# Two transformer layers on one core: three stage seams reordered, and the routed blocks' upper products two blocks ahead of the lower ones

### What is the reference?

```python
def reference(x, ...):                          # x: 16 x 256 x 128, f32; 4096 tokens of 128 channels
    x = layernorm(x + L0_attn(x))               # local attention, 16 heads; then a 128-512-128 gelu MLP
    x = layernorm(x + L0_ffn(x))                # 8 experts, every token through each, times its gate:
        # logits = x @ gate.T; kth = the (tokens*6)-th smallest of all logits
        # gates = logits * (logits >= kth); h = gelu_tanh(x @ w1[e].T + b1[e])
        # out = sum over e of gates[e] * (h @ w2[e].T + b2[e])
    x = layernorm(x + L1_attn(x))               # 4 local heads (window 128), 12 causal linear heads
    x = layernorm(x + L1_ffn(x))                # top 2 of 8 experts for each token:
        # scores = softmax(x @ gate_w), top 2, normalised
        # y = gelu(x @ w1[e] + b1[e]) @ w2[e] + b2[e]; out = sum of score * y
    return x
```

### What was edited?

In the dense stage, VectorE takes the MLP jobs' logits out one step earlier, at the end of step s-1 instead of the start of step s; in steps 3 to 8 both remainders of a job are written in the same step; and from step 69 (`CLOSING`) on the remaining remainders go ahead of the folds, two folds go ahead of a chunk's scaling, and TensorE transposes that chunk behind its down product instead of ahead of it. In the second attention, the engines no longer wait at the start for all buffers to be cleared, but each where it first needs one, and GpSimd clears in another order. In the routed blocks, `hidden` of block b+2 instead of b+1 goes ahead of `down(b)`, the transposes of block b+4 follow `down(b)` instead of block b+3's going ahead of it, and `hh` and `hl` have three buffers.

```diff
+CLOSING = JOBS - 1 - LEAD
...
+            def whole_low(s):
+                return M_JOBS <= s + LEAD + 3 and s - 1 < M_JOBS
+
             for s in range(BEGIN, END):
-                c = s - 3
-                if 0 <= c < M_JOBS:
-                    left_full(dve, "logits", c)
-                    ins = dve.tensor_copy(keep["logits"][:, tiles(c), :],
-                                          PB[:, 0:4 * E].rearrange("p (a e) -> p a e", a=4))
-                    ins.then_inc(s_["pb_free"], 1)
...
-                if 0 <= s + LEAD - 1 < JOBS:
+                if 0 <= s + LEAD - 1 < JOBS and s <= CLOSING and not whole_low(s - 1):
                     low(s + LEAD - 1, 1)
...
-                elif is_pair(s - 1):
+                elif is_pair(s - 1) and s <= CLOSING:
                     fold(s - 1)
+                if s == CLOSING:
+                    low(s + LEAD, 0)
+                    low(s + LEAD, 1)
+                    fold(s)
                 post = ("post", s - 1) if 0 <= s - 1 < M_JOBS else ("epost", ended[s]) if s in ended else None
...
-                if 0 <= s + LEAD < JOBS:
+                if 0 <= s + LEAD < JOBS and s < CLOSING:
                     low(s + LEAD, 0)
+                if s == CLOSING:
+                    fold(s + 1)
+                    fold(s + 2)
...
+                if whole_low(s):
+                    low(s + LEAD, 1)
+                c = s - 2
+                if 0 <= c < M_JOBS:
+                    left_full(dve, "logits", c)
+                    ins = dve.tensor_copy(keep["logits"][:, tiles(c), :],
+                                          PB[:, 0:4 * E].rearrange("p (a e) -> p a e", a=4))
+                    ins.then_inc(s_["pb_free"], 1)
...
-                if s in ended:
-                    e = ended[s]
-                    pe.wait_ge(s_["pb_free"], left[("epost", e)])
-                    pe.wait_ge(s_["acc_done"], sorted(ended).index(s) + 1)
-                    turned(PB, "pb_full", lambda a: acc[:, e, a * P:(a + 1) * P])
+                if s in ended and s != CLOSING:
+                    turned_sum(s)
...
                 if 0 <= s < JOBS:
                     down(s)
+                if s in ended and s == CLOSING:
+                    turned_sum(s)
```

The second attention (the waits for cleared buffers), and the routed blocks:

```diff
-        def ready(eng):
-            eng.wait_ge(keep["att_in"], 16 * 5)
-            eng.wait_ge(s["cleared"], 6)
+        CLEARED_VALUES, CLEARED_PAD, CLEARED_ALL = 5, 6, 7
...
-            ready(act)
+            act.wait_ge(keep["att_in"], 16 * 5)
...
                 if what == "features":
+                    if n == 0:
+                        act.wait_ge(s["cleared"], CLEARED_VALUES)
...
-            ready(pe)
+            pe.wait_ge(keep["att_in"], 16 * 5)
...
         def halves(b):
-            p = b % 2
+            h, p = hf[b % 2], b % 3
...
-                wait(dve, s["y_full"], b - 1)
+                wait(dve, s["y_full"], b - 2)
...
         halves(0)
+        halves(1)
         table_counts(dve, 1)
         for b in range(NBLK):
-            if b + 1 < NBLK:
-                halves(b + 1)
             if b + 2 < NBLK:
+                halves(b + 2)
                 target(b + 2)
...
-        down(0)
-        for b in range(1, NBLK):
+        for b in range(NBLK):
...
-            if b + 1 < NBLK:
-                hidden(b + 1)
-            if b + 3 < NBLK:
-                turned(b + 3)
+            if b + 2 < NBLK:
+                hidden(b + 2)
             if b == MORE:
                 pe.wait_ge(s["bias_done"], 2)
             down(b)
+            if b + 4 < NBLK:
+                turned(b + 4)
```

More of the change, by code:

```diff
@@ L939, in fold @@
                         sums.link(ins)
+            def whole_low(s):
+                return M_JOBS <= s + LEAD + 3 and s - 1 < M_JOBS
             closed = 0
             for s in range(BEGIN, END):
-                c = s - 3
-                if 0 <= c < M_JOBS:
-                    left_full(dve, "logits", c)
-                    ins = dve.tensor_copy(keep["logits"][:, tiles(c), :],
-                                          PB[:, 0:4 * E].rearrange("p (a e) -> p a e", a=4))
-                    ins.then_inc(s_["pb_free"], 1)
-                    if c == M_JOBS - 1:
-                        dve.wait_ge(s_["pb_free"], left[("logits", c)] + 1)
                 c = s + LEAD + 2
@@ L1002, in _ @@
                         ins.then_inc(s_["var0_done"], 1) if a == 3 else first.inc(ins)
+                if whole_low(s):
[6 more added lines that the diff above has]
+                    ins.then_inc(s_["pb_free"], 1)
+                    if c == M_JOBS - 1:
+                        dve.wait_ge(s_["pb_free"], left[("logits", c)] + 1)
                 if post:
@@ L1023, in _ @@
                 if raw_pair(s) is not None:
+                    assert s < CLOSING
                     fold(raw_pair(s))
@@ L1062, in turned, with turned_sum @@
                 ins.then_inc(s_[full], 1)
+            def turned_sum(s):
+                e = ended[s]
+                pe.wait_ge(s_["pb_free"], left[("epost", e)])
+                pe.wait_ge(s_["acc_done"], sorted(ended).index(s) + 1)
+                turned(PB, "pb_full", lambda a: acc[:, e, a * P:(a + 1) * P])
             for s in range(BEGIN, END):
@@ L1189, in blocks_1 @@
     hf = [m.sb(f"hf{p}", [P, FB, BLOCK]) for p in range(2)]
-    hh = [m.sb(f"hh{p}", [P, FB, BLOCK], F16) for p in range(2)]
-    hl = [m.sb(f"hl{p}", [P, FB, BLOCK], F16) for p in range(2)]
+    hh = [m.sb(f"hh{p}", [P, FB, BLOCK], F16) for p in range(3)]
+    hl = [m.sb(f"hl{p}", [P, FB, BLOCK], F16) for p in range(3)]
     which = m.sb("which", [P, 2, 2])
@@ L1338, in scalar @@
         hidden(0)
+        hidden(1)
+        act.wait_ge(s["gt_full"], 1)
+        act.activation(gts[:], GT, ACT.Copy).then_inc(s["gt_done"], 1)
+        turned(3)
         for b in range(NBLK):
@@ L1341, in scalar @@
                 biases(1)
-            if b + 1 == EARLY:
+            if b + 2 == EARLY:
                 act.wait_ge(s["bias_done"], 2)
-            if b + 1 < NBLK:
-                hidden(b + 1)
-            if b == 0:
-                act.wait_ge(s["gt_full"], 1)
-                act.activation(gts[:], GT, ACT.Copy).then_inc(s["gt_done"], 1)
-            if b + 3 < NBLK:
-                turned(b + 3)
+            if b + 2 < NBLK:
+                hidden(b + 2)
             weighed(b)
+            if b + 4 < NBLK:
+                turned(b + 4)
         fetch(act, 1)
@@ L1437, in halves @@
                 dve.wait_ge(s["gelu_done"], 2 * b + i + 1)
-                wait(dve, s["y_full"], b - 1)
-                dve.tensor_copy(hh[p][:, f], hf[p][:, f]).then_inc(s["high_own"], 1)
+                wait(dve, s["y_full"], b - 2)
+                dve.tensor_copy(hh[p][:, f], h[:, f]).then_inc(s["high_own"], 1)
                 dve.wait_ge(s["high_own"], 2 * b + i + 1)
-                dve.tensor_tensor(hl[p][:, f], hf[p][:, f], hh[p][:, f], ALU.subtract).then_inc(s["lo_done"], 1)
+                dve.tensor_tensor(hl[p][:, f], h[:, f], hh[p][:, f], ALU.subtract).then_inc(s["lo_done"], 1)
         return target, halves
@@ L1518, in down @@
         def down(b):
-            p = b % 2
+            p = b % 3
             pe.wait_ge(s["lo_done"], 2 * b + 2)
@@ L1733, in _ @@
             for v in va:
[L1734 to L1737, removed]
+                ins = pool.memset(v[:], 0.0)
+            ins.then_inc(s["cleared"], 1)
             pool.wait_ge(s["cleared"], 1)
@@ L1742, in _ @@
             pool.memset(gv[:, :, GW:GW + 1], 1.0).then_inc(s["cleared"], 1)
+            pool.memset(mpad[:], 0.0).then_inc(s["cleared"], 1)
+            for v in ctxn:
+                pool.memset(v[:], 0.0)
             for w in words:
@@ L1745, in _ @@
             pool.memset(chosen[:, 4], 0.0).then_inc(s["cleared"], 1)
-            ready(pool)
+            pool.wait_ge(keep["att_in"], 16 * 5)
+            pool.wait_ge(s["cleared"], CLEARED_ALL)
             def step(what, n):
@@ L1846, in step @@
                 if what == "rows":
+                    if n == 0:
+                        act.wait_ge(s["cleared"], CLEARED_ALL)
                     act.wait_ge(s["xn_done"], n + 1)
@@ L1875, in _ @@
         def _(dve):
-            ready(dve)
+            dve.wait_ge(keep["att_in"], 16 * 5)
             def step(what, n):
@@ L1917, in step @@
                 if what == "pad":
+                    if n == 0:
+                        dve.wait_ge(s["cleared"], CLEARED_PAD)
                     dve.wait_ge(s["max_done"], n + 1)
@@ L1930, in step @@
                 if what == "divide" or what == "context" and n < NB - 1:
+                    if n == 0:
+                        dve.wait_ge(s["cleared"], CLEARED_ALL)
                     dve.wait_ge(s["ctx_full"], n + 1)
```

### Where does the old version spend its time?

How to read it: one execution, slowest core, us unless ns; L and a number is a source line. 1 busy time by engine, 2 the same in 40 slices (tenths; PEclk the granted TensorE clock), 3 DMA queues, 4 the chain that set the end, 5 groups by cost and what they waited for, 6 DMA issues and landing times. The chain is left out here.

```text
span 1067.2 us, 28947 instructions
## 1 busy us (share of the span) xinstructions
PE 943.8 (88%) x10222; PEld 605.5 (57%) x10222; DVE 860.5 (81%) x2328; ACT 756.9 (71%) x1476; POOL 403.4 (38%) x568
## 2 busy tenths in 40 slices
PE   5999999984888999999999999478888874899995
PEld 3888888862444444444444444146565653788862
DVE  4999988846888999878899999747888866888854
ACT  3666666646888888888888878147667653688854
POOL 4555555433443100000000000122478867666653
PEclk9999999986999999999999999869999985999998
DMA  8322222000001200032222222010011102232318
GB/s 275 125 105 105 104 104 105 25 2 20 1 21 60 71 1 1 19 96 79 70 76 74 73 75 79 2 46 29 31 52 48 57 27 69 79 84 82 86 48 217
DMA packets 61004, 72.60 MB, mean 68 GB/s; under 512 B 8874, under 2 KB 37804, under 8 KB 60864
## 3 DMA queue, kind: packets, MB, share of 16 engines
q1 hardware_dynamic: 50080, 59.36, 18.0%
q0 software_dynamic: 4544, 8.60, 2.4%
q10 hardware_dynamic: 6240, 2.79, 1.0%
HBM read 40.14 MB, written 31.49 MB: 67 GB/s over the span
## 5 line engine op out<-in xcount | busy, mean ns | idle before, releaser
L807 ACT ACTIVATE d__hf<-d__HB,dense__d 128x512 f32<-128x512 f32 x288 | 185.1, 680 | 40.4 <-PE d__HB L1033 39.3
L866 DVE TENSOR_TENSOR d__hl<-d__hf,d__hh 128x1024 f16<-128x1024 f32 x144 | 174.8, 1223 | 20.1 <-ACT d__hh L812 17.9
L812 ACT ACTIVATE d__hh<-d__hf 128x1024 f16<-128x1024 f32 x144 | 152.2, 1057 | 4.6
L780 POOL TENSOR_SCALAR d__rstd<-d__mv 128x4 f32<-128x4 f32 x16 | 14.9, 934 | 361.1 <-DVE d__mv L990 361.1
L1031 PE MATMUL d__YB<-d__hh,d__w2h 128*128 128x512 f16 x288 | 110.4, 383 | 4.7 <-DVE d__tmp L923 4.7
L1031 PE MATMUL d__HB<-d__xh,d__w1h 128*128 128x512 f16 x288 | 111.1, 386 | 0.1
L1032 PE MATMUL d__HB<-d__xl,d__w1h 128*128 128x512 f16 x288 | 110.9, 385 | 0.0
L1033 PE MATMUL d__HB<-d__xh,d__w1l 128*128 128x512 f16 x288 | 110.8, 385 | 0.0
L1032 PE MATMUL d__YB<-d__hl,d__w2h 128*128 128x512 f16 x288 | 110.7, 384 | 0.0
L1033 PE MATMUL d__YB<-d__hh,d__w2l 128*128 128x512 f16 x288 | 110.5, 384 | 0.0
L316 POOL TENSOR_SCALAR_AFFINE_SELECT a__pt<-a__pt 128x512 f32<-128x512 f32 x128 | 81.2, 657 | 74.3 <-ACT a__pt L364 74.2
(11 more groups left out here) (402 smaller groups left out, 2538.7 us busy)
## 6 DMA issues: line engine op xcount, KB each, us to landing
rows<-a__blank SPq DMA_DIRECT2D x72, 268.0 KB, 3.3
d__G<-gates SPq DMA_DIRECT2D x64, 256.0 KB, 3.1
c__xin<-rows SPq DMA_DIRECT2D x39, 134.0 KB, 2.3
dense__stage<-e_w SPq DMA_DIRECT2D x16, 256.0 KB, 3.1
b__stage<-e_w SPq DMA_DIRECT2D x32, 128.0 KB, 2.2
c__yb<-parts SPq DMA_DIRECT2D x8, 256.0 KB, 8.3
c__yb<-parts ACTq DMA_DIRECT2D x8, 256.0 KB, 9.2
out<-c__xo SPq DMA_DIRECT2D x8, 256.0 KB, 2.3
```

The source lines that it names most:

```text
L807: act.activation(hf[:, q, f], HB[:, f], gelu, scale=1.0 / WS, bias=b1[:, at:at + 1]).then_inc(s_["h_free"], 1)
L812: act.activation(hh[:, j % (LEAD + 1), f - 1:f + 1], hf[:, q, f - 1:f + 1], ACT.Copy).then_inc(s_["hi_done"], 1)
L866: dve.tensor_tensor(hl[:, p, f], hf[:, q, f], hh[:, p, f], ALU.subtract).then_inc(s_["lo%d_done" % i], 1)
```

### What were the times without the change?

| what | value |
|---|---|
| median of 3 runs (lowest, highest) | 1070.25 us (1065.46, 1070.94) |
| the profiled execution | 1068.97 us, its span 1067.2 us |
| busy shares | TensorE 88%, VectorE 81%, ScalarE 71%, GpSimd 38% |
| L866 VectorE, remainder of the dense stage, 128x1024 | x144, mean 1223 ns |
| L1441 VectorE, remainder of the routed blocks, 128x512 | x78, mean 695 ns |
| L1287 GpSimd, scatters of the routed blocks | x78, mean 1038 ns |

### What was expected?

Each change was priced where its own wait ends last, with VectorE setting the pace at the dense stage's end and nearly full in the routed blocks; 4 + 2.2 + 2 + 1 = 9 from 1070.25 gave 1061 us, range 1055.5 to 1066.5.

### What happened to the run time?

The kernel needs nearly the same time, 0.31% less.

The whole change took 1066.53 us in the median of 20 runs (1060.98 to 1070.35), the kernel before 1070.16 us (1063.17 to 1074.04): a ratio of 0.9969, 95% interval 0.9954 to 0.9983. It is faster by some 3.3 us (the ratio; 3.6 by the medians), a third of what was forecast. Single runs of either kernel spread by 10 us, so the two profiles (span 1067.2 us before, 1063.4 after) are best read stretch by stretch.

The account below looks back on a forecast made before the run.

Parts of the forecast that it names:

- the routed blocks' order two ahead: Routed blocks: hidden two blocks ahead and no wait of the last down product for its halves, 1 us each, 2 together.
- The end of the dense stage: Dense stage's end: subtractions and accumulator freeing go first, so the last chunk's transposes and the chain behind come 4 us earlier.
- The waits for cleared buffers: Second attention's start: TensorE's first transposes need none of the cleared buffers, so about 2.2 us of waiting go.
- The MLP jobs: Dense jobs' first part: the subtraction moved ahead may give 1 to 2 us, the layer norm may take it back; counted 1.
- The start of the routed blocks: Routed blocks while VectorE builds the second table: order two ahead carries TensorE over part of its idle time, 1 us.
- the unlikely ways: Routed blocks: late table stalls TensorE, VectorE slows against GpSimd's scatters by 0.2 us a block; about 1078 us, slower 0.04.
- The end of the routed blocks: Routed blocks' end: the last down product no longer waits for its own halves, another 1 us.

### Why was the prediction wrong?

The forecast was 1061 us, a sum of 9 us over four places (its terms add to 9.2), and the time came out at 1066.5 us, 3.3 us under before. The main cause is that the routed blocks' order two ahead, booked as a gain of 2 us, is a loss: alone, with all else as before, it took 1073.88 us, 1.0027 times the kernel before (1.0006 to 1.0048). The changes to the dense stage and the second attention without it took 0.9939 times the time of before (0.9916 to 0.9962), on the chip where the whole change took 0.9973 (0.9951 to 0.9994).

- **The end of the dense stage, 4 us: right, a little low.** The subtractions and the freeing of the accumulator ahead of the layer norm let the last down product start after a wait of 1.13 us instead of 4.21. The stretch up to the last chunk's transposes took 331.5 and 332.3 us in the two profiles without the change and 326.7 to 326.9 in the six with it, 4.7 us less from the kernel before to the kernel after.
- **The waits for cleared buffers, 2.2 us: right.** The stretch from those transposes to the second attention's first ones fell from 9.5 us to 7.6 in the same six profiles. The two together give 6.7 us, where 6.2 were forecast.
- **The MLP jobs, 1 us: nothing.** The forecast moved a subtraction ahead there and said itself that the layer norm behind it might take the gain back. That stretch took 114.81 us before and 114.08 to 115.75 with the change. The wait only changed its reason. TensorE's rows of the timeline, before:

```profile
321.85 0.66 PE L1061 MATMUL d__PB<-keep__ident,d__accm 128*128 128x128 f32 x4 [1.61 <-DVE keep__logits L946]
330.54 0.66 PE L1061 MATMUL d__PB<-keep__ident,d__accm 128*128 128x128 f32 x4 [1.61 <-DVE keep__logits L946]
```

and after:

```profile
321.63 0.63 PE L1075 MATMUL d__QB<-keep__ident,keep__xa 128*128 128x128 f32 x4 [1.15 <-DVE keep__xa L1021]
...
347.72 0.63 PE L1075 MATMUL d__QB<-keep__ident,keep__xa 128*128 128x128 f32 x4 [1.70 <-DVE keep__xa L1021]
```

The 1.61 us ahead of the transposes were VectorE taking out the logits. They are gone, but now TensorE waits more for the layer norm's result (`keep__xa`), which VectorE writes behind one more subtraction and the logits. In all, TensorE stood idle for 25.0 us of that stretch before and 24.8 after.

- **The start of the routed blocks, a gain of 1 us: the step that failed.** The prediction had seen that the second block table comes later and that block loads could stall TensorE, but put this among the unlikely ways, together with a GpSimd that slows VectorE in every block. The stall happened, without the second half. The same matmuls stand ahead of the transposes of block 7, the first block of the second table, in both orders. Before, TensorE waited 2.95 us on the way there for VectorE's high halves and remainders (`hh`, `hl`); with the order two ahead it did not, and was there 19.3 us after the first up product instead of 23.3. But VectorE now puts one more block's halves ahead of the table, which ended 20.1 us in instead of 17.6, and the fetch of block 7 goes out only then. So TensorE waited 3.9 us and went on 23.2 us in, where it had been before, and all that the longer lead had won was spent: 128.81 us from the first up to the last down product, against 128.78 before. With a first table of nine blocks, one constant, the wait was gone and the stretch took 125.88 and 126.65 us; the time was then 0.9940 of before, on the chip where the whole change took 0.9973.
- **What the wait costs beyond itself.** The prediction had no term for this. In two of three profiles with the wait that stretch took 131.3 to 131.4 us. In all three TensorE's granted clock falls to half in the wait (0.50) and stays there behind it: for about 3 us in one profile of the whole change, 6 in the other, and 5 with the routed part alone. In the five profiles without this wait it is 1.00 from block 7's transposes to the last down product. Between the two profiles of the whole change that part differs by 2.3 us; 3 us more at half rate account for 1.5 of them, and the last down product's wait for its remainders, 0.78 us in the one and none in the other, for the rest. The Trainium skill, "TensorE: Matmul & The Clock Gate", section "What's actually happening", says that the number of matmuls at the low rate varies from run to run in one and the same kernel. The two profiles of the whole change agree: waits of 3.90 and 3.94 us, then 3 and 6 us at half rate.
- **The end of the routed blocks, a gain of 1 us: mostly not won, and lost again by GpSimd.** The last down product was to wait no longer for its own halves. It did so in one of the five profiles of the order two ahead, that of the kernel after; in the other four it still waited 0.78 to 1.02 us, against 1.09 before. What did change is that the last blocks' outputs come closer together: in the kernel after, the last three are weighed 1.3 and 1.7 us apart. GpSimd needs 2.55 us for a block's two scatters and falls behind: its last scatter started 4.9 us behind the last down product instead of 2.8, and the sums of the fetched parts began 11.0 us behind it instead of 9.4. The five profiles of the order two ahead show 10.0 to 11.0 us there, the three of the order one ahead 9.43. No run changed the scatters alone.

The account for the time, by the two profiles of the whole change: 6.7 us from the dense stage's end and the second attention's start, less 1.1 to 1.6 at the scatters and 0 to 2.7 at the wait, leaves 2.4 to 5.6; 3.3 was measured. With the routed blocks and the MLP jobs at nothing the forecast's other two terms, 6.2 us, give 1064 us; the measured 1066.5 lies behind that because the routed order is a loss.

### What carries over to other kernels?

A longer lead means that every input of the leading step is wanted earlier. Ask for each of them when it will be there, and above all for one that is computed on the side, like an address table; in an engine's fixed order a single early wait, here 3.9 us, holds up work that is ready behind it. Where the next engine in the chain takes 2.55 us a block, as GpSimd does here, bringing the last blocks closer together than that saves nothing. And when the engine that sets the pace is already busy almost throughout (TensorE 104.0 of 105.5 us before, from block 7's transposes to the last down product), there is only the stage's start and end to win.

### What did the runs show of the hardware that was not expected?

The same code up to the dense stage took 240.8 to 245.6 us from one profile to the next, at a granted clock of 0.91 down to 0.50 in the first attention's end (222 to 240 us). The second attention took 203.2 us up to the first routed product in one profile and 205.9 to 207.3 in the seven others; from 690 to 720 us the clock was 0.94 in the one and 0.61 to 0.73 in the others. No run shows what sets these draws. So a difference of a third of a per cent between two single runs says nothing here, while stretches cut at the same events tell the kernels apart: the dense one took 326.7 to 326.9 us in the six profiles with the change and 331.5 and 332.3 in the two without, the one behind it 7.6 and 9.5.
